# A two-layer stack on eight cores: the attention's feature order, its prefix scan and its PSUM operands are changed

### What is the reference?

```python
# x: (8, 1024, 128), 16 heads of HS = 8
q, k, v = split(x @ W_qkv.T)
q = softmax(q, axis=-1) * HS ** -0.5
k_exp = exp(k - max(k, axis=tokens))
k_exp_cumsum = cumsum(k_exp, axis=tokens)
kv_cumsum = cumsum(einsum('bhtc,bhtd->bhtcd', k_exp, v), axis=tokens)
kv = kv_cumsum / (k_exp_cumsum[..., None] + 1e-9)
xo = einsum('bhtc,bhtcd->bhtd', q, kv)
x = layernorm(x + xo @ W_out.T)
```

### What does the change do?

The outer products, the sums and the products are laid out as head, value feature, key feature, so that the key feature is innermost; the reduction then reads memory in order, and the eight matmuls of `group_out` take stationaries of 128 columns that lie eight elements apart. From the second batch on, the running sum takes two keys a step (512 steps); of the four wanted sums of each block, two are copied by ScalarE as before and two are made by a VectorE addition. VectorE takes the queries and, in tiles 1 to 7, the centred projection straight from PSUM, where ScalarE had copied them to SBUF; the variance of those tiles goes to bank 7.

```diff
+        def var_bank(t):
+            return 7 if 0 < t < NF - 1 else post_bank(t)
+        def centred(t):
+            return yc if var_bank(t) == post_bank(t) else bank[:, post_bank(t), :]
...
-                ko = room_of(kexp, t)[:, at].rearrange("p (h c o) -> p h c o", c=HS, o=1)
-                vo = room_of(val, t)[:, at].rearrange("p (h o d) -> p h o d", o=1, d=HS)
-                return pl.tensor_tensor(to.rearrange("p (h c d) -> p h c d", c=HS, d=HS),
+                ko = room_of(kexp, t)[:, at].rearrange("p (h o c) -> p h o c", c=HS, o=1)
+                vo = room_of(val, t)[:, at].rearrange("p (h d o) -> p h d o", o=1, d=HS)
+                return pl.tensor_tensor(to.rearrange("p (h d c) -> p h d c", c=HS, d=HS),
...
-            def evac_queries(t):
-                act.wait_ge(s("q_ps"), t + 1)
-                ge(act, s("qsh_done"), t)
-                a.activation(qtok, bank[:, 5, :], ACT.Copy).then_inc(s("qtok_done"), 1)
...
-                a.activation(zq.rearrange("p (w j) -> p w j", w=WANT),
-                             zT.rearrange("p (j w) -> p w j", w=BLOCK)[:, BLOCK - WANT:, :], ACT.Copy).then_inc(
+                a.activation(zq.rearrange("p (w j) -> p w j", w=WANT)[:, 1::2, :],
+                             zT[:, 0:T // 2].rearrange("p (j w) -> p w j", w=BLOCK // 2)[:, 2:4, :], ACT.Copy).then_inc(
...
-                a.activation(yc, bank[:, post_bank(t), :], ACT.Copy)
+                if var_bank(t) == post_bank(t):
+                    a.activation(yc, bank[:, post_bank(t), :], ACT.Copy)
...
-                pe.wait_ge(s("qtok_done"), t + 1)
+                pe.wait_ge(s("qsh_done"), t + 1)
...
-                    t_ = mm(to, prod[g % 2][:, i * P:(i + 1) * P], ident, start=(window == 0 and i == 0), stop=(i == HS - 1))
+                    t_ = mm(to, prod[g % 2].rearrange("p (n c) -> p c n", c=HS)[:, i, :], ident, start=(window == 0 and i == 0), stop=(i == HS - 1))
...
-                mm(bank[:, post_bank(t), :], jmat, sq, start=True, stop=True).then_inc(s("var_ps"), 1)
+                if t == 1:
+                    pe.wait_ge(s("st_done"), kept_before[-1])
+                mm(bank[:, var_bank(t), :], jmat, sq, start=True, stop=True).then_inc(s("var_ps"), 1)
...
+                pairs = kexpT.rearrange("p (i o) -> p o i", o=2)
+                link(v_.tensor_tensor_scan(zT[:, 0:T // 2], pairs[:, 0, :], pairs[:, 1, :], 0.0, ALU.add, ALU.add))
+                before_key = zT[:, 0:T // 2].rearrange("p (j w) -> p w j", w=BLOCK // 2)[:, 1:3, :]
+                key = kexpT.rearrange("p (j r) -> p r j", r=BLOCK)[:, BLOCK - WANT::2, :]
+                v_.tensor_tensor(zq.rearrange("p (w j) -> p w j", w=WANT)[:, 0::2, :], before_key, key, ALU.add).then_inc(
...
-                dve.wait_ge(s("qtok_done"), t + 1)
+                dve.wait_ge(s("q_ps"), t + 1)
-                v_.tensor_reduce(qmax, heads(qtok), AX, ALU.max).then_inc(s("qmax_done"), 1)
+                v_.tensor_reduce(qmax, heads(bank[:, 5, :]), AX, ALU.max).then_inc(s("qmax_done"), 1)
-                v_.tensor_tensor(heads(qsh), heads(qtok), wide(qmax, HS), ALU.subtract).then_inc(s("qsh_done"), 1)
+                v_.tensor_tensor(heads(qsh), heads(bank[:, 5, :]), wide(qmax, HS), ALU.subtract).then_inc(s("qsh_done"), 1)
...
-                v_.tensor_tensor(xnorm, yc, rstd, ALU.mult).then_inc(s("xnorm_done"), 1)
+                v_.tensor_tensor(xnorm, centred(t), rstd, ALU.mult).then_inc(s("xnorm_done"), 1)
...
-                    to = prod[g % 2].rearrange("p (c h d) -> p h c d", h=NH, d=HS)[:, h * nh:(h + 1) * nh]
-                    sums = bank[:, h, :].rearrange("p (h c d) -> p h c d", c=HS, d=HS)
-                    q = qn[:, c * P + h * n:c * P + (h + 1) * n].rearrange("p (h c o) -> p h c o", c=HS, o=1)
+                    to = prod[g % 2][:, h * TILE:(h + 1) * TILE].rearrange("p (h d c) -> p h d c", c=HS, d=HS)
+                    sums = bank[:, h, :].rearrange("p (h d c) -> p h d c", c=HS, d=HS)
+                    q = qn[:, c * P + h * n:c * P + (h + 1) * n].rearrange("p (h o c) -> p h o c", c=HS, o=1)
...
-                v_.tensor_reduce(heads(xo[i % 2]), prod[g % 2].rearrange("p (c h d) -> p h d c", c=HS, d=HS), AX,
+                v_.tensor_reduce(heads(xo[i % 2]), prod[g % 2].rearrange("p (h d c) -> p h d c", c=HS, d=HS), AX,
```

More of the change, by code:

```diff
@@ L214, in stack_model @@
         val = [cw.take(T) for _ in range(2)]
-        qtok = cw.take(TILE)
+        cw.take(TILE)
         qsh, eq, lz, qn, qT, zq = (cw.take(TILE) for _ in range(6))
@@ L737, in scale_of @@
                 act.wait_ge(s("var_ps"), t + 1)
-                a.activation(lnv, bank[:, 4, :], ACT.Ln, bias=eps_c[:]).then_inc(s("lnv_done"), 1)
+                a.activation(lnv, bank[:, var_bank(t), :], ACT.Ln, bias=eps_c[:]).then_inc(s("lnv_done"), 1)
                 act.wait_ge(s("lnv_done"), t + 1)
@@ L760, in _ @@
             key_exp(0)
-            evac_queries(0)
             evac_values(0)
@@ L801, in _ @@
                 if t == 0:
-                    evac_queries(1)
                     key_exp(1)
@@ L832, in _ @@
                     evac_kexp(t + 2)
-                if ahead:
-                    evac_queries(t + 2)
                 if more:
@@ L1101, in turn_kexp @@
                 if t == 0:
-                    pe.wait_ge(s("qtok_done"), 1)
+                    pe.wait_ge(s("qsh_done"), 1)
                 ge(pe, s("zs_done"), t)
@@ L1133, in turn_queries @@
                 else:
-                    pe.wait_ge(s("qtok_done"), t + 2)
+                    pe.wait_ge(s("qsh_done"), t + 2)
                 for c in range(CH):
@@ L1589, in key_sums @@
                 ge(dve, s("z_ps"), 0 if b == 0 else b + NO - 1)
-                v_.tensor_tensor_scan(zT, one_c[:].broadcast_to([P, T]), kexpT, 0.0, ALU.mult, ALU.add).then_inc(
+                if b == 0:
+                    v_.tensor_tensor_scan(zT, one_c[:].broadcast_to([P, T]), kexpT, 0.0, ALU.mult, ALU.add).then_inc(
+                        s("zT_done"), 1)
+                    return
+                pairs = kexpT.rearrange("p (i o) -> p o i", o=2)
[3 more added lines that the diff above has]
+                v_.tensor_tensor(zq.rearrange("p (w j) -> p w j", w=WANT)[:, 0::2, :], before_key, key, ALU.add).then_inc(
                     s("zT_done"), 1)
@@ L1808, in _ @@
             key_max(0)
+            query_shift(0)
             mask_keys(0)
             key_sums(0)
-            query_shift(0)
             query_sum(0)
```

### What did one profiled run look like?

The page is one execution under the profiler, slowest core; times in us unless marked ns, Lnnn a source line. Parts: engine busy times, 40 slices in busy tenths (PEclk is TensorE's granted clock), DMA queues, the critical chain, the costliest instruction groups (busy, mean ns, idle before and its releaser), DMA issues.

```text
span 579.4 us, 6945 instructions; the slowest of 8 cores (576.0 to 579.4 us)
## 1 busy us (share of the span) xinstructions
PE 507.1 (88%) x2178; PEld 340.7 (59%) x2178; DVE 464.5 (80%) x659; ACT 265.7 (46%) x438; POOL 351.5 (61%) x322
## 2 busy tenths in 40 slices
PE   4878789697789897989999999898899979989797
PEld 3555556364436554446776777575576646766575
DVE  0699898979999999858579868887877787888733
ACT  0352535152423353322744566453454824534886
POOL 3349959998939797820246676668585645565100
PEclk9889789798979999989999999998999998989799
DMA  8700101000100000100000000000000000000001
GB/s 234 236 9 29 36 2 38 0 34 3 37 0 1 36 1 1 38 0 0 1 2 1 2 0 2 0 1 1 2 0 1 0 2 1 2 1 1 0 0 38
DMA packets 3076, 11.45 MB, mean 20 GB/s; under 512 B 416, under 2 KB 1008, under 8 KB 2784
## 3 DMA queue, kind: packets, MB, share of 16 engines
q1 hardware_dynamic: 2448, 9.84, 5.3%
q10 hardware_dynamic: 288, 0.66, 0.4%
q0 software_dynamic: 304, 0.51, 0.3%
HBM read 10.49 MB, written 0.52 MB: 19 GB/s over the span
## 4 chain that ended last, share of the span: by engine, by line
PE 47%; DVE 30%; issue 11%; POOL 4%; ACT 4%; DMA 2%; DVEq 0%; ACTq 0%; POOLq 0%
PE bank L1310 6%; PE bank L1155 5%; PE bank L1311 5%; PE bank L1312 5%; PE bank L1167 3%; DVE work L1875 3%; DVE work L1884 3%; PE bank L1200 3%; DVE work L1634 2%; POOL h_lo L613 2%; DMA shape_c<-in_shape_c 2%; PE bank L1341 2%; PE bank L1150 2%; DVE work L1640 2%; DVE prod_b L1658 2%
## 5 line engine op out<-in xcount | busy, mean ns | idle before, releaser
L613 POOL TENSOR_TENSOR h_lo<-work,h_hi 128x512 fp32r<-128x512 f32 x81 | 105.4, 1303 | 115.4 <-ACT h_hi L862 107.1
L936 ACT ACTIVATE work<-bank,vec 128x512 f32<-128x512 f32 x81 | 55.6, 686 | 86.4 <-PE bank L1312 86.1
L1875 DVE SCALAR_TENSOR_TENSOR work<-bank,vec,work 128x512 f32<-128x512 f32 x81 | 60.8, 750 | 28.0 <-ACT work L936 18.0
L1310 PE MATMUL bank<-t_hi,w_lo 128*128 128x512 f32 x162 | 79.0, 488 | 0.6 <-ACT work L853 0.6
L515 POOL TENSOR_TENSOR x<-work 128x1024 f32<-128x1024 f32 x26 | 56.6, 2179 | 19.5 <-issue 8.6
L1311 PE MATMUL bank<-t_lo,w_hi 128*128 128x512 f32 x162 | 65.6, 405 | 0.0
L1312 PE MATMUL bank<-t_hi,w_hi 128*128 128x512 f32 x162 | 65.3, 403 | 0.0
L515 POOL TENSOR_TENSOR work<-work 128x1024 f32<-128x1024 f32 x23 | 51.7, 2267 | 17.7 <-ACT work L692 11.4
L862 ACT ACTIVATE h_hi<-work 128x512 fp32r<-128x512 f32 x81 | 50.6, 625 | 23.3 <-DVE work L1884 13.8
L1884 DVE TENSOR_TENSOR work<-work,bank 128x512 f32<-128x512 f32 x72 | 49.5, 687 | 14.2 <-PE bank L1341 10.5
L1167 PE MATMUL bank<-work,shape_c 128*128 128x512 f32 x60 | 34.5, 705 | 20.8 <-DVE work L1658 20.8
(11 more groups left out here) (326 smaller groups left out, 1175.2 us busy)
## 6 DMA issues: line engine op xcount, KB each, us to landing
xT<-in_keys_x SPq DMA_DIRECT2D x8, 512.0 KB, 3.5
x<-in_token_x SPq DMA_DIRECT2D x1, 1792.0 KB, 22.4
x<-in_w_moe SPq DMA_DIRECT2D x1, 1728.0 KB, 17.3
x<-in_token_x SPq DMA_DIRECT2D x1, 512.0 KB, 10.0
tern_w<-in_tern_w SPq DMA_DIRECT2D x1, 512.0 KB, 4.6
out<-work SPq DMA_DIRECT2D x4, 128.0 KB, 2.0
w_l<-in_w_l SPq DMA_DIRECT2D x1, 458.0 KB, 22.4
shape_c<-in_shape_c ACTq DMA_DIRECT2D x1, 384.0 KB, 11.6
```

The lines of the kernel that those rows point to most:

```text
L613: pl.tensor_tensor(h_lo[v % DEEP][:], hid[v % DEEP], h_hi[v % DEEP][:].bitcast(F32), ALU.subtract).then_inc(s("h_lo_done"), 1)
L936: a.activation(silu[v % DEEP], bank[:, v % 2, :], ACT.Silu, bias=vcol("b1", u) if u < PAIRS else vcol("sb1")).then_inc(s("silu_done"), 1)
L1310: mm(to, w_lo[:, blk, :], hi, start=start, stop=False)
L1875: v_.scalar_tensor_tensor(upb[v % DEEP], bank[:, 2 + v % 2, :], vcol("b3", u) if u < PAIRS else vcol("sb3"), silu[v % DEEP], ALU.add, ALU. ...
```

### How fast was the old version?

| what | value |
|---|---|
| median of three runs | 581.5 us |
| profiled execution, its own time | 581.25 us |
| span of its slowest core (cores 576.0 to 579.4) | 579.4 us |
| busy in the span: TensorE, VectorE, ScalarE, GpSimd | 88%, 80%, 46%, 61% |
| 110 to 225 us (four tiles), VectorE busy | 110.1 of 115 us |
| the same stretch, TensorE busy | 101.3 us |
| the same stretch, GpSimd busy | 95.0 us |
| the same stretch, TensorE idle for a product of VectorE ahead of a group's sums (line 1167) | 17.4 us |
| weight loads of line 1200 there: count, mean | 64, 227 ns |
| the same loads' matmuls, mean | 306 ns |

### What did the forecast say?

VectorE was taken to set the attention's pace; 5.8 us off its tile would save 3.1 us in each of seven tiles, 22 us, plus about 2 us in two own tiles: 24 us less, 557.5 us, range 549 to 568.

### Did it help?

Slower: a run takes 0.79% more time than it did.

The kernel takes 585.99 us (median of six runs, 584.74 to 588.97) against 581.6 us before. The ratio is 1.0079 with a 95% interval of 1.005 to 1.0109: slower by 0.8%, about 4.6 us, where 24 us less had been forecast. The mean granted clock of TensorE did not fall: 0.961 to 0.973 on the cores of the profiled execution, 0.946 to 0.958 before. Every ratio that is given with an interval leaves out the runs in which one die got a lower granted clock than the other and took over 1% longer.

A forecast was written before the change was run, and what follows sets the result against it.

The forecast's parts named there:

- The strided stationaries should be free: TensorE's group sums: weight loads eight elements apart cost nothing extra, as the turned keys' columns, also eight apart, load in 189 ns.
- The way to a slower kernel that the prediction named: TensorE's group sums: strided loads at 0.6 us each, 6 us more in seven tiles, about 600 us; chance of slower 0.04.
- the reductions over key features: VectorE, three groups a tile: about 0.65 us less each by reading contiguous columns, 1.9 to 2.2 us together.
- The normalisation: VectorE, each tile: 2.67 us from SBUF becomes a product with one PSUM operand at 0.69 us, saving 2.0 us.
- the query shift: VectorE, each tile: from 1.65 to about 0.7 us, saving 0.9 us.
- The fourth term: VectorE's key sums, each tile: the 3.04 us scan halves, an SBUF addition of 256 columns joins it, net saving 0.9 us.
- The 22.5 us that the prediction leaves VectorE: Attention: VectorE's work left in a tile, some 22.5 us, after 5.8 us of savings.
- The gain that was left: Attention: period from 28.75 to 25.6 us, 22 us over seven tiles, about 2 us in the two own tiles.
- Nothing behind the attention moved of itself: After the attention: everything stays as it was and moves forward by 24 us.
- VectorE's products stayed at 0.69 us: VectorE in the attention: the products themselves stay near 0.69 us.
- ScalarE's lost copies: ScalarE in the attention: it loses 1.8 us of work, which is off the path.

### Why was the prediction wrong?

**The main cause.** The change made the kernel slower because the eight stationaries (the operands that TensorE loads as weights) of each group that TensorE sums became columns eight elements (32 bytes) apart. There are twelve such groups, one in each of the first eight of the nine tiles and four in the last. The median of their 192 fp32 weight loads went from 192 to 337 ns, and a run of 16 from 1.95 us at a granted clock of 1.00 to 3.85. That made TensorE the busiest engine (28.5 of 30 us in the middle of the attention, 26.1 before), so that the time taken off VectorE no longer counted. With that one index expression undone, which leaves the same work but adds up other columns, the changed kernel took 571.7 instead of 586.1 us; with it alone put into the kernel before, that took 593.9 and 594.1 us in two of three runs and 601.5 in the third, in which two cores had a lower granted clock, instead of 581.5 us. Computing the right sums, with VectorE writing the products of these groups so that the stationaries are contiguous, the changed kernel took 583.4 us on a second chip, on which the kernel before took 593.8.

**The step that failed: "The strided stationaries should be free".** It rested on turned (transposed) keys, also eight apart, whose loads take 189 ns, which looks like the 192 ns of ordinary contiguous loads. But the turned keys are loads for transposes, and their partner is the contiguous load for a transpose, which the trace of before has too, in the turned sums of line 1126. From the lines of before by source, core 0 (least, median, greatest ns):

```profile
L1111 PEld LDWEIGHTS bank<-shape_c,work x64: 139/188/226, 20.3 to 219.4; 128*128 128x128 f32 x64
...
L1126 PEld LDWEIGHTS bank<-shape_c,work x36: 138/142/229, 24.4 to 239.3; 128*128 128x128 f32 x36
...
L1200 PEld LDWEIGHTS bank<-shape_c,prod_b x32: 187/192/192, 268.8 to 283.5; 128*128 128x128 f32 x32
```

142 ns contiguous and 188 strided: like beside like, the stride already cost a third more. Line 1111 shows it by itself: its first eight loads, of keys that still lie side by side (20.3 to 26.1 us), take 139 to 144 ns. In the ordinary loads the stride costs 145 ns. The way to a slower kernel that the prediction named was this very one, a load slower in ordinary fp32 matmuls than in transposes. Its kind was right and it was given far too little chance (0.04 for slower); its sizes, 0.6 us a load and about 600 us, were too large, and by its own terms (557.5 us, seven tiles 4.4 us longer, three or four runs of 6 us in the last) they would even give 606 to 612.

The Trainium skill, page "SBUF — State Buffer", section "Door 1: The DMA port swizzle", says that SBUF reads go by lines of 16 bytes and that for fp32 a stride of up to four elements is free. The loads here agree in so far as columns two apart (197 ns) are free and columns eight apart (337 ns) are not; no run took columns four apart.

**VectorE's savings: right for three of four terms.** Forecast were 1.9 to 2.2 us a tile from the reductions over key features; 3 x 0.74 = 2.2 came. The normalisation gave the 2.0 us forecast, the query shift 1.0 for 0.9. The fourth term missed even its sign: the key sums (a scan of half the steps and an added addition) should have become 0.9 us cheaper and take 2.0 + 2.5 for 3.04 us, 1.5 more. Together that is 3.7 us a tile instead of 5.8. (The 22.5 us that the prediction leaves VectorE is 22.2 by its own row, 29.18 of 30 us for 28.75 less 5.8; nothing rests on it.) The timelines of the kernel after, core 0, VectorE and then GpSimd, show why:

```profile
221.66 2.05 DVE L1598 TENSOR_TENSOR_SCAN work<-work 128x512 f32<-128x512 f32 x1
223.74 2.61 DVE L1601 TENSOR_TENSOR work<-work 128x256 f32<-128x256 f32 x1
226.27 0.68 DVE L1651 TENSOR_TENSOR work<-bank,work 128x512 f32<-128x512 f32 x1
```

```profile
220.67 1.95 POOL L523 TENSOR_TENSOR x<-work 128x1024 f32<-128x1024 f32 x1 [3.07 <-DVE x L1616]
222.70 3.16 POOL L556 TENSOR_TENSOR x<-x 128x1024 f32<-128x1024 f32 x1
```

The addition of 256 columns ends 0.5 us after the GpSimd addition beside it (226.35 after 225.86), whose remaining 2.1 us it sat out; the shortest of its seven took 0.63 us. The scan likewise ends 1.1 us after the GpSimd product (223.71 after 222.62), and its shortest took 1.22. The new addition from SBUF operands had been charged at what its size suggests, although the trace of before shows a VectorE multiplication of two SBUF operands at 2,670 ns and one with a PSUM operand at 685. This did not decide the outcome: with the old scan put back alone, the changed kernel gained nothing (585.7 to 593.1 us in three runs). The Trainium skill, page "SBUF — State Buffer", section "SBUF: two separate sides", says that a VectorE operation with two SBUF inputs and a GpSimd operation that reads SBUF lock each other out for a whole instruction. The trace agrees.

**The gain that was left: mis-sized, 24 us forecast, 10 came.** Even with contiguous stationaries the changed kernel was only 9.8 us faster (0.9831 of 581.5), not 24. The forecast took 115 us for four tiles as the period, 28.75 us, and a new one of 25.6. But a tile in the middle (tile 6, counted from 0) took 26.16 us before (205.03 to 231.19), and takes 25.67 with contiguous stationaries (195.83 to 221.50), both to within 0.02 us on cores 1, 4 and 6 too: the new period was nearly right, the old one was an average over tile 4 as well, whose 32.8 us (146.05 to 178.86) hold 8.4 us of VectorE splitting a bias (151.45 to 159.81), and over stretches at a low granted clock (0.83 from 138 to 164 us). The saving is 0.5 us in such a tile, not 3.1. On core 0, whose attention ended 12.8 us sooner, the rest came from the core's own two tiles (2.4 us), tile 2 (2.6), tile 4 (3.3), tile 7 (3.1), which has no key sums to make, and tiles 3 and 5 (0.5 each). Not all of it is VectorE's saving: in tile 7 a run of 16 took 3.13 us before, in a stretch at a low granted clock, and 1.95 with contiguous stationaries, which is 1.2 of the 3.1 us, and from 138 to 164 us the clock was 0.83 in the one and 0.93 in the other.

Why 0.5 only? VectorE's timeline on core 0 in tile 6, first in the kernel before, then in the changed kernel with contiguous stationaries:

```profile
209.46 1.65 DVE L1619 TENSOR_TENSOR work<-work 128x512 f32<-128x512 f32 x1
211.41 1.45 DVE L1658 TENSOR_TENSOR work<-bank,work 128x512 f32<-128x512 f32 x2 [0.31 <-PE bank L1155]
```

```profile
199.54 0.69 DVE L1630 TENSOR_TENSOR work<-bank,work 128x512 f32<-128x512 f32 x1
202.22 1.45 DVE L1669 TENSOR_TENSOR work<-bank,work 128x512 f32<-128x512 f32 x2 [1.99 <-PE bank L1155]
203.70 1.22 DVE L1677 TENSOR_REDUCE work<-work 128x128 f32<-128x1024 f32 x1
204.84 1.68 DVE L1584 TENSOR_TENSOR work<-work,place 128x8 f32<-128x8 f32 x1
```

In a tile's first group TensorE adds up four products, which takes 7.1 us (195.83 to 202.94) from VectorE's last product of the tile before, and 7.1 us before the change too. VectorE has its last reduction and the query shift to do meanwhile, and what those became cheaper by (1.7 us of the saved time) has turned into waiting for TensorE: 1.99 us, where it was 0.31. What is left on the path from a tile's first product to its last is two reductions and the normalisation, 3.5 us. The dearer key sums take 1.5 of it back, and the masking of eight columns as much again: it takes 1.68 us here, where it sits out a GpSimd product (204.54 to 206.49), and took 0.15 in the same tile before, where it started just ahead of one. That leaves the 0.5 us measured. This account is read from the timelines; no run changes the masking or the first group alone.

**What held.** Nothing behind the attention moved of itself: from the first feed-forward matmul to the end core 0 took 301.7 us before and 304.2 after, 1.9 of the difference being the last run of 16, and 301.6 with contiguous stationaries. VectorE's products stayed at 0.69 us. That ScalarE's lost copies are off the path was not tested; ScalarE was busy 12.5 of 30 us before and 9.5 after.

### What carries over to other kernels?

When a layout is turned round for one reader, price it for every reader, and price a stride against the contiguous instance of the very same kind of instruction: ordinary load beside ordinary load, transpose beside transpose. If a layout suits VectorE and not TensorE, let the engine that writes the operand reorder it; here a VectorE product out of PSUM did so at no cost (0.68 us either way). A period is taken from one tile's start to the next, not from a stretch divided by a count, and a VectorE operation with two SBUF operands beside a busy GpSimd is priced by what is left of its neighbour as well as by its own size (2.6 us for an addition that took 0.63 at its shortest).

### What did the runs show of the hardware?

- An fp32 weight load of 128 columns takes 192 ns contiguous, 197 with columns 8 bytes apart and 337 with columns 32 bytes apart; for a transpose 142 and 188 (contiguous, 32 bytes). The 192 and 337 are at a granted clock of 1.00, as is the 197; where the clock was lower, contiguous loads took up to 337.
- A VectorE reduction of 1,024 fp32 columns by eights takes 1,220 ns when the eight lie side by side and 1,956 when they lie 512 bytes apart; the product that reads PSUM eight columns apart takes the same 0.68 us as the one that reads it in order.
- A VectorE operation on eight columns of SBUF took 1.68 us when it began 0.3 us after a GpSimd product of 1.95 us, and 0.15 when it began just ahead of one.
